# A stack of four graph layers on eight cores: the last recurrent step divided three to one, and the engines' orders rewritten

## The diff under test

Step 19 (part 19) now has three graphs and step 20 (the second part) one, where each had two: the instructions of part 19 are 384 columns wide and those of part 20 are 128. The final two stores hold three graphs and one. The lists of all four engines and the bank numbers are written anew; no step is added or dropped. These steps change engine: AL:0, AM:0, DF:2, DF:20, HW:7, 9, 10 and 16, LO:3, LO:8 and ZD:8 go from VectorE to GpSimd; HW:8, 13 and 17, LO:2, LO:7 and ZD:9 from GpSimd to VectorE; PK:1 and HI:9, 15 and 16 from VectorE to ScalarE; HI:8 and U:14,1 from ScalarE to VectorE. HI is the f16 high part of a new h, LO its low part. Where the diff is cut, whole lines of the lists are left out.

```diff
@@ -52,7 +52,7 @@
 
 
 def graphs_of(s):
-    return range(GB) if s < LAST else range(GB // 2) if s == LAST else range(GB // 2, GB)
+    return range(GB) if s < LAST else range(GB - 1) if s == LAST else range(GB - 1, GB)
 
 
 def part_of(s):
 ORDER = {
     "tensor": """
...
-        S:9@4,5 S:10@6,7 KQ:3@3 U:8@1,0 O:6@2 PT:7@4,5 S:11@6,7 PT1:0@2 O:7@4 O1:0@5 U:9@2,3 PT:8@6,5 S:12@0,1
-        T:18@6 GR:17@4 AG:18@5 GI:17@6 T:19@4 GH:18@0 GR:18@2 AG:19@1 GU:18@7 GI:18@6 AG:20@1 GH:19@0 GR:19@7 GR:20@6
-        GH:20@1 GI:19@7 GI:20@2 GU:19@6 GU:20@3 XT:1@2 PH:3@7 XT:2@3 XT:3@2 XT:4@7
...
+        S:9@6,7 PT:6@0,3 KQ:3@1 S:10@4,5 U:8@2,3 O:6@0 PT:7@6,7 S:11@4,5 PT1:0@0 O:7@6 O1:0@2 PT:8@7,4 U:9@3,5
+        GR:17@3 T:18@7 GU:17@1 GI:17@3 AG:18@0 GH:18@7 T:19@2 GR:18@6 AG:19@3 GU:18@2 GI:18@0 AG:20@3 GR:19@6 GR:20@2
+        GH:19@3 GH:20@7 GI:19@0 GI:20@2 GU:19@6 GU:20@7 XT:1@2 PH:3@3 XT:2@7 XT:3@3 XT:4@2
     """,
     "scalar": """
-        PX PF PK:0 LA:0,0 PQ HT:0,0 PG:0 PG:1 PB KQ:0 PL:0 LA:0,1 PO U:0,0 U:0,1 PL:1 HT:0,1 LA:0,2 LK:0 PW:0 PW:1
...
-        GU:16 T:18 GR:17 AG:18 T:19 GU:17 GN:17 AG:19 GR:18 GU:18 AG:20 XT:0 GN:18 GR:19 GR:20 GN:19 GN:20 GU:19 GU:20
-        XT:1 XT:2 XT:3 XT:4
+        PF PX PK:0 LA:0,0 HT:0,0 PQ PB PK:1 PG:0 PG:1 KQ:0 LA:0,1 PL:0 PO U:0,0 U:0,1 PL:1 HT:0,1 LA:0,2 U:1,0 PW:0
...
+        GN:16 GU:16 GR:17 T:18 HI:16 AG:18 GU:17 T:19 GN:17 AG:19 GR:18 GU:18 XT:0 AG:20 GN:18 GR:19 GR:20 GN:19 GU:19
+        GU:20 GN:20 XT:1 XT:2 XT:3 XT:4
     """,
     "gpsimd": """
-        PC LN:0,0 LN:0,1 LN:0,2 XB:0 XB:1 LN:0,3 PL:0 PL:1 AM:1 NM:0,0 NM:0,1 KB:1,0 KB:1,1 NM:1,0 NM:1,1 NM:2,0
...
-        LN:2,2 LN:1,3 LN:3,1 LA:3,1 DF:1 LO:1 XL:2 LN:2,3 LN:3,2 XL:3 LO:2 J:2 LN:3,3 J:3 LO:5 LO:6 HW:8 LO:7 ZD:9
-        HW:11 ZD:13 HW:13 HW:14 HW:15 LO:15 ZD:17 HW:17 ZD:18 ZD:20 HW:19 HW:20
+        PC LN:0,0 AL:0 AM:0 LN:0,1 LN:0,2 XB:0 XB:1 PL:0 PL:1 LN:0,3 AM:1 NM:0,0 NM:0,1 KB:1,0 KB:1,1 NM:1,0 NM:1,1
...
+        XL:1 LO:0 LN:2,2 LN:1,3 LN:3,1 LA:3,1 DF:1 LO:1 XL:2 LN:2,3 XL:3 LN:3,2 DF:2 J:2 LN:3,3 LO:3 J:3 LO:5 LO:6
+        ZD:8 LO:8 HW:7 HW:9 HW:10 HW:11 ZD:13 HW:14 HW:15 LO:15 HW:16 ZD:17 ZD:18 HW:19 DF:20 ZD:20 HW:20
     """,
     "vector": """
-        LN:0,0 AL:0 AM:0 PK:1 LN:0,1 HT:0,0 PQ LN:0,2 PG:0 PG:1 KQ:0 KB:0,0 KB:0,1 S:0 S:1 PE PW:0 LN:0,3 SM:0 SM:1 PS
...
-        GI:16 AG:17 DF:16 ZD:16 HW:16 HI:16 LO:16 GM:17 AG:18 GI:17 XT:0 DF:17 AG:19 GM:18 GI:18 AG:20 DF:18 GM:19
-        GM:20 GI:19 GI:20 HW:18 DF:19 DF:20 ZD:19 XT:1 XT:2 XT:3 XT:4
+        LN:0,0 HT:0,0 PQ LN:0,1 LN:0,2 PG:0 PG:1 KQ:0 KB:0,0 KB:0,1 S:0 S:1 PW:0 SM:0 LK:1 PE SM:1 LN:0,3 PS HT:0,1
...
+        ZD:16 GM:17 XT:0 LO:16 AG:18 GI:17 DF:17 AG:19 GM:18 GI:18 AG:20 HW:17 DF:18 GM:19 GM:20 GI:19 GI:20 HW:18
+        DF:19 ZD:19 XT:1 XT:2 XT:3 XT:4
     """,
 }
```

More of the change, by code:

```diff
@@ L117 @@
[L117 to L126, removed]
@@ L127 @@
-        GU:14@3 GH:15@6 GR:15@4 GU:15@2 GI:15@3 GR:16@6 GI:16@7 T:17@3 GH:16@6 GH:17@2 AG:17@4 XT:0@3 GU:16@6 GU:17@7
-        T:18@6 GR:17@4 AG:18@5 GI:17@6 T:19@4 GH:18@0 GR:18@2 AG:19@1 GU:18@7 GI:18@6 AG:20@1 GH:19@0 GR:19@7 GR:20@6
-        GH:20@1 GI:19@7 GI:20@2 GU:19@6 GU:20@3 XT:1@2 PH:3@7 XT:2@3 XT:3@2 XT:4@7
+        PH:0@0 PH:1@1 PH:2@0 HT:0,0@1 PB@0 PQ@2 PG:0@1 PG:1@0 KQ:0@2 PO@3 U:0@0,2 S:0@4,5 HT:0,1@3 S:1@0,1 U:1@2,6
+        PW:0@7 U:2@4,2 PS@5 S:2@0,1 S:3@6,7 PW:1@4 HT:0,2@5 KQ:1@3 PW:2@0 PW:3@1 U:3@6,7 PT:0@3,4 KQ:2@5 ADJ:0@4
@@ new lines @@
+        S:4@2,3 O:0@0 PT:1@1,4 S:5@2,3 PT:2@0,1 O:1@4 PW:4@6 S:6@4,5 O:2@1 ADJ:1@0 PT:3@2,3 ADJ:2@4 ADJ:3@5 O:3@2
+        S:7@0,1 U:4@7,4 U:5@6,5 PT:4@2,4 PT:5@6,3 U:6@2,4 S:8@5,6 HT:0,3@3 U:7@7,4 HT:1,0@0 O:4@1 O:5@5 V1:0@0 D1:0@2
+        S:9@6,7 PT:6@0,3 KQ:3@1 S:10@4,5 U:8@2,3 O:6@0 PT:7@6,7 S:11@4,5 PT1:0@0 O:7@6 O1:0@2 PT:8@7,4 U:9@3,5
+        U:10@2,4 S:12@0,1 U:11@3,5 O:8@6 PT:9@7,4 PT:10@0,2 U:12@7,4 S:13@0,1 O:9@2 O:10@6 Z:0@3 S:14@0,1 PT:11@2,6
+        U:13@5,2 O:11@6 H:0@3,6 HT:1,1@0 U:14@1,3 Y:0@6 D1:1@4 V1:1@3 PT:12@2,4 PT:13@5,3 S:15@6,7 HT:1,2@4 O:12@2
@@ new lines @@
+        PT1:1@1 U:15@5,3 HT3:0@2 O1:1@1 O:13@4 AG:0@2 D1:2@1 GH:0@0 GR:0@6 GI:0@1 GU:0@2 V1:2@5 PT:14@4,0 Z:1@6
+        PT:15@7,1 PT1:2@4 O:14@0 O1:2@7 H:1@6,1 O:15@2 T:1@3 Y:1@0 AG:1@1 GH:1@3 GR:1@2 Z:2@1 HT:1,3@0 GI:1@2 GU:1@3
+        D1:3@0 H:2@1,2 V1:3@0 HT3:1@1 Y:2@2 PT1:3@3 AG:2@6 O1:3@3 GR:2@7 T:3@6 GH:2@3 GH:3@0 GI:2@1 AG:3@6 GU:2@3
+        GR:3@0 Z:3@1 GU:3@2 H:3@3,1 HT3:2@2 GI:3@3 Y:3@1 T:4@2 GH:4@0 AG:4@1 AG:5@2 GH:5@3 GR:4@6 GR:5@2 GI:4@3
+        HT3:3@6 GU:4@7 AG:6@6 GI:5@2 GU:5@3 T:7@2 GR:6@6 GI:6@3 GH:6@7 GH:7@2 AG:7@0 GU:6@1 GH:8@7 T:8@3 GU:7@1 AG:8@0
@@ new lines @@
+        GR:7@3 GR:8@6 T:9@3 T:10@0 GI:7@2 GI:8@6 AG:9@3 GU:8@2 AG:10@6 GH:9@7 GH:10@2 GR:9@0 GI:9@6 GI:10@3 GU:9@0
+        T:11@7 GR:10@6 AG:11@1 GU:10@7 GH:11@0 GR:11@1 GU:11@3 T:12@1 T:13@2 GI:11@7 GH:12@3 AG:12@6 GH:13@7 AG:13@2
+        GR:12@1 GI:12@6 GU:12@0 GU:13@1 GI:13@6 T:14@3 GR:13@0 AG:14@1 GH:14@3 T:15@0 T:16@2 GR:14@7 AG:15@6 GI:14@0
+        GU:14@7 AG:16@3 GR:15@2 GI:15@7 GH:15@6 XT:0@2 GU:15@0 GR:16@6 T:17@7 GI:16@3 GH:16@0 GH:17@6 AG:17@7 GU:16@1
+        GR:17@3 T:18@7 GU:17@1 GI:17@3 AG:18@0 GH:18@7 T:19@2 GR:18@6 AG:19@3 GU:18@2 GI:18@0 AG:20@3 GR:19@6 GR:20@2
@@ L130 @@
+        GH:19@3 GH:20@7 GI:19@0 GI:20@2 GU:19@6 GU:20@7 XT:1@2 PH:3@3 XT:2@7 XT:3@3 XT:4@2
     """,
     "scalar": """
-        PX PF PK:0 LA:0,0 PQ HT:0,0 PG:0 PG:1 PB KQ:0 PL:0 LA:0,1 PO U:0,0 U:0,1 PL:1 HT:0,1 LA:0,2 LK:0 PW:0 PW:1
-        U:1,0 U:1,1 PS PW:2 U:2,0 E:0 E:1 KQ:1 HT:0,2 E:2 PW:3 LK:3 KQ:2 E:3 U:3,0 PT:2,0 PT:2,1 E:4 LK:5 PW:4 E:5
-        X1:0 LK:6 U:4,0 LA:0,3 PT:4,0 PT:4,1 PT:5,0 PT:5,1 U:6,1 E:6 HT:1,0 HT:0,3 E:7 V1:0 E:8 PT:6,0 KQ:3 E1:0 LK:9
-        PT:7,0 PT:7,1 LK:10 PT1:0 E:9 E:10 X1:1 LK:11 U:10,1 E:11 LK:12 LA:2,0 E:12 LK:13 Z:0 E:13 X1:2 H:0 U:12,0
@@ L136 @@
[L136 to L140, removed]
@@ L141 @@
-        GU:9 GN:9 GR:10 T:11 GN:10 AG:11 GU:10 GU:11 GR:11 T:12 T:13 AG:12 GN:11 AG:13 GR:12 HI:11 GN:12 GU:12 T:14
-        GU:13 GR:13 AG:14 T:15 T:16 GN:13 GR:14 AG:15 AG:16 GN:14 GU:14 GR:15 GU:15 HI:14 GN:15 GR:16 T:17 AG:17 GN:16
-        GU:16 T:18 GR:17 AG:18 T:19 GU:17 GN:17 AG:19 GR:18 GU:18 AG:20 XT:0 GN:18 GR:19 GR:20 GN:19 GN:20 GU:19 GU:20
-        XT:1 XT:2 XT:3 XT:4
+        PF PX PK:0 LA:0,0 HT:0,0 PQ PB PK:1 PG:0 PG:1 KQ:0 LA:0,1 PL:0 PO U:0,0 U:0,1 PL:1 HT:0,1 LA:0,2 U:1,0 PW:0
@@ new lines @@
+        LK:0 U:1,1 U:2,0 PS E:0 E:1 KQ:1 PW:1 PW:2 HT:0,2 E:2 PW:3 LK:3 KQ:2 E:3 U:3,0 PT:2,0 PT:2,1 E:4 LK:5 PW:4 E:5
+        X1:0 LA:0,3 LK:6 PT:4,0 PT:4,1 PT:5,0 PT:5,1 U:4,0 U:6,1 E:6 HT:0,3 HT:1,0 E:7 V1:0 E:8 PT:6,0 E1:0 KQ:3 LK:9
+        PT:7,0 PT:7,1 LK:10 PT1:0 E:9 E:10 X1:1 LK:11 U:10,1 E:11 LK:12 LA:2,0 E:12 LK:13 Z:0 E:13 X1:2 H:0 PL:2
+        HT:1,1 U:12,0 U:12,1 U:13,0 LK:14 U:13,1 V1:1 PT:12,0 PT:12,1 E1:1 HT:1,2 PT:13,0 PT:13,1 LK:15 PT1:1 N:0
+        HT3:0 E:14 AG:0 E:15 GR:0 LA:2,1 E1:2 GN:0 GU:0 Z:1 PT1:2 V1:2 PT:15,1 HI:0 U:15,1 H:1 X1:3 T:1 AG:1 LA:2,2
@@ new lines @@
+        GR:1 GH:1 Z:2 HT:1,3 GU:1 GN:1 H:2 N:1 E1:3 HT3:1 V1:3 PT1:3 AG:2 T:3 GH:2 GR:2 GH:3 AG:3 LA:2,3 GN:2 GR:3 Z:3
+        GU:2 GU:3 H:3 HI:2 N:2 HT3:2 I:2 T:4 GN:3 AG:4 AG:5 GH:4 GH:5 GR:4 N:3 GR:5 HT3:3 HI:3 I:3 AG:6 GN:4 GN:5 GU:4
+        GU:5 T:7 GR:6 AG:7 HI:4 GU:6 GN:6 T:8 AG:8 GU:7 GR:7 GR:8 T:9 T:10 GN:7 GN:8 GU:8 AG:9 AG:10 GR:9 GN:9 T:11
+        GU:9 AG:11 GR:10 GU:10 HI:7 HI:9 GN:10 GR:11 GU:11 T:12 T:13 AG:12 GN:11 AG:13 GR:12 HI:11 GN:12 GU:12 GU:13
+        T:14 GR:13 AG:14 T:15 GN:13 GR:14 AG:15 T:16 GN:14 GU:14 GR:15 AG:16 HI:14 GN:15 GU:15 GR:16 T:17 HI:15 AG:17
@@ L145 @@
+        GN:16 GU:16 GR:17 T:18 HI:16 AG:18 GU:17 T:19 GN:17 AG:19 GR:18 GU:18 XT:0 AG:20 GN:18 GR:19 GR:20 GN:19 GU:19
+        GU:20 GN:20 XT:1 XT:2 XT:3 XT:4
     """,
     "gpsimd": """
-        PC LN:0,0 LN:0,1 LN:0,2 XB:0 XB:1 LN:0,3 PL:0 PL:1 AM:1 NM:0,0 NM:0,1 KB:1,0 KB:1,1 NM:1,0 NM:1,1 NM:2,0
-        NM:2,1 NM:3,0 NM:3,1 KB:2,0 AM:2 NM:4,0 NM:4,1 KB:2,1 NM:5,0 NM:5,1 LN:1,0 LA:1,0 NM:6,0 NM:6,1 XB:2 AM:3
-        NM:7,0 NM:7,1 AL:1 NM:8,0 NM:8,1 KB:3,0 KB:3,1 XL:0 NM:9,0 NM:9,1 NM:10,0 NM:10,1 LN:2,0 XB:3 NM:11,0 NM:11,1
```

32 lines of the change are left out of this document (17 added, 15 removed).

## The program it belongs to

```python
def _gru_cell(m, h, w_ih, w_hh, b_ih, b_hh):
    gi = m @ w_ih.T + b_ih
    gh = h @ w_hh.T + b_hh
    i_r, i_z, i_n = jnp.split(gi, 3, axis=-1)
    h_r, h_z, h_n = jnp.split(gh, 3, axis=-1)
    r = jax.nn.sigmoid(i_r + h_r)
    z = jax.nn.sigmoid(i_z + h_z)
    n = jnp.tanh(i_n + r * h_n)
    return (1.0 - z) * n + z * h
...
    A = (adj != 0).astype(x.dtype)
    h = x
    for l in range(weight.shape[0]):
        m = jnp.einsum('bnd,de->bne', h, weight[l])
        agg = jnp.einsum('bij,bid->bjd', A, m)
        h = _gru_cell(agg, h, w_ih, w_hh, b_ih, b_hh)
    return h * mask[..., None]
```

## Baseline

| | |
|---|---|
| time, median of 3 runs | 249.39 us (247.78 to 251.5) |
| the profiled execution's own time | 248.04 us |
| its span, slowest core | 246.0 us (cores 243.9 to 246.0) |
| PE (TensorE matmul) busy | 233.2 us, 95% |
| DVE (VectorE) busy | 215.4 us, 88% |
| ACT (ScalarE) busy | 202.8 us, 82% |
| POOL (GpSimd) busy | 128.7 us, 52% |
| chain that ended last | PE 82%, DVE 8%, ACT 4%, issue 3% |

### Its profile

The page is one execution under the profiler, slowest core; times in us unless marked ns, Lnnn a source line. Parts: engine busy times, 40 slices in busy tenths (PEclk is TensorE's granted clock), DMA queues, the critical chain, the costliest instruction groups (busy, mean ns, idle before and its releaser), DMA issues.

```text
span 246.0 us, 5689 instructions; the slowest of 8 cores (243.9 to 246.0 us)
## 1 busy us (share of the span) xinstructions
PE 233.2 (95%) x1689; PEld 160.1 (65%) x1689; DVE 215.4 (88%) x734; ACT 202.8 (82%) x546; POOL 128.7 (52%) x149
## 2 busy tenths in 40 slices
...
GB/s 133 210 235 143 3 0 3 1 1 4 0 4 0 3 3 0 0 3 1 4 0 3 0 1 3 0 3 1 0 3 1 3 0 0 3 0 1 3 43 129
DMA packets 9951, 5.82 MB, mean 24 GB/s; under 512 B 321, under 2 KB 9793, under 8 KB 9922
## 3 DMA queue, kind: packets, MB, share of 16 engines
...
## 4 chain that ended last, share of the span: by engine, by line
PE 82%; DVE 8%; ACT 4%; issue 3%; POOL 1%; DVEq 0%; ACTq 0%; POOLq 0%
PE banks L512 14%; PE banks L514 14%; PE banks L513 14%; PE banks L656 12%; PE banks L645 5%; PE banks L764 3%; PE banks L751 3%; PE banks L524 2%; DVE logit L1328 2%; PE banks L624 2%; PE banks L698 2%; PE banks L533 1%; PE banks L709 1%; PE banks L544 1%; PE banks L588 1%
## 5 line engine op out<-in xcount | busy, mean ns | idle before, releaser
L919 ACT ACTIVATE prob<-prob,negmax 128x128 f32<-128x128 f32 x128 | 49.8, 405 | 0.1
L1134 POOL TENSOR_TENSOR prob<-prob,rowinv 128x512 f32<-128x512 f32 x30 | 34.0, 1152 | 10.2 <-DVE rowinv L1352 10.0
L656 PE MATMUL banks<-u_t,probT 128*128 128x128 f32 x256 | 31.3, 277 | 0.0
L656 PEld LDWEIGHTS banks<-u_t,probT 128*128 128x128 f32 x256 | 30.1, 192 | 1.3 <-DVE probT L1358 0.2
L1328 DVE CUSTOM_DVE_ANT_0 logit<-banks,l_mask_t 128x128 f32<-128x128 f32 x128 | 28.0, 284 | 1.0 <-PE banks L624 1.0
L1182 POOL TENSOR_TENSOR hs_lo<-hs,hs_hi 128x512 f16<-128x512 f32 x10 | 12.5, 1251 | 30.0 <-DVE hs_hi L1506 12.0
L919 ACT ACTIVATION_READ_ACCUMULATOR prob<-prob,negmax 128x1 f32 x128 | 26.1, 204 | 0.0
L512 PE MATMUL banks<-agg_hi_t,wih_hi 128*128 128x512 f16 (+1 forms) x63 | 23.2, 369 | 0.4 <-DVE agg_lo_t L1445 0.4
L512 PE MATMUL banks<-hs_hi,whh_hi 128*128 128x512 f16 (+1 forms) x63 | 23.2, 369 | 0.1
L514 PE MATMUL banks<-hs_hi,whh_lo 128*128 128x512 f16 (+1 forms) x63 | 23.2, 369 | 0.0
L514 PE MATMUL banks<-agg_hi_t,wih_lo 128*128 128x512 f16 (+1 forms) x63 | 23.2, 369 | 0.0
...
## 6 DMA issues: line engine op xcount, KB each, us to landing
...
```

Of the source, the lines that this page charges most:

```text
L656: last = mm(bank_of(st)[:, 0:D], probT[:, b % RPT, cols(h)], u_t[:, b % RU, cols(h)], start=(h == 0), stop=(h == HEADS - 1))
L919: a.activation(prob[:, b % RP, cols(h)], prob[:, b % RP, cols(h)], ACT.Exp, scale=sign, bias=negmax[:, b % RP, h:h + 1], accum_out=rowsum[ ...
L1134: p.tensor_tensor(four(prob[:, b % RP, c]), four(prob[:, b % RP, c]), rowinv[:, b % RP, 4 * half:4 * half + 4].unsqueeze(2) .broadcast_to( ...
```

## On the chip

Slower: a run takes 1.2% more time than it did.

The changed kernel takes 251.62 us (median of 4 runs, 251.37 to 252.43), against 249.1 us (median of 4) for the kernel before. The ratio of the two is 1.0115, with a 95% interval of 1.0065 to 1.0166: slower. The profiled execution took 251.37 us.

A forecast was written before the change was run, and what follows sets the result against it. The prediction took TensorE to bound the kernel nearly everywhere, with gains only from its gaps and the tail: 249.4 - 0.2 (tail) - 0.5 (orders) = 248.7 us, range 246.5 to 250.7.

The forecast's parts named there:

- TensorE bounds the kernel: Nearly everywhere, fully busy in the recurrent stage from 195 us (15.00 of 15.00 us); gain only from gaps and the end.
- The orders give back about 0.5 us of the idle time: New engine lists: of TensorE's 3.6 us of gaps at 24 to 48 us and 0.8 us later, some 0.5 us returns.
- The total of the idle time is what matters: Unstated assumption: TensorE's gaps were counted as sums, 3.6 us at 24 to 48 us and 0.8 us at 132 to 150.
- The tail yields 0.2 us: After the last gates: last h about 0.2 us later, one multiply-add and one transpose fewer give back some 0.4 us.
- The store: End of the span, behind the last multiply-adds: named as following them, with no change in its time counted.
- The strongest way to the other side: Attention or recurrent stage: new lists make TensorE wait for VectorE, a bank or GpSimd; 251.5 us, no chance of its own.
- Within 2%: Whole kernel: time within 2% of the kernel before, chance 0.92; faster or slower by over 2%, 0.04 each.

## Afterwards

### Why the prediction was wrong

The forecast was 248.7 us, 0.7 us faster, in a range of 246.5 to 250.7. Measured were 251.62 us against 249.1, a ratio of 1.0115 (1.0065 to 1.0166). So the direction was wrong and the range too low.

**The main cause** is the rewritten lists. They cost 1.5 us in the recurrent stage on every core (109.05 us, 107.56 before) and, near 40 us, a fall of TensorE's clock worth 1.3 to 1.5 us on five of eight cores, so that the slowest core has both. Two smaller losses lie behind the last gate matmul. Place by place:

1. Near 40 us, 1.3 to 1.5 us on five of eight cores. The new list makes TensorE wait 0.99 and 0.83 us, with 0.6 us between them, for banks that VectorE has still to empty, and on five cores the granted clock then fell from 2.4 to 1.2 GHz for some 3 us. With matmuls that nobody needs repeated in that idle time, no core of the profiled execution fell there, and over all timed ones the cores with a mean clock below 0.98, a rough sign of the fall, went from 11 in 32 to 1 in 32. The time of that kernel was only 0.4 us lower, as its last store took 0.6 us longer on average. By the Trainium skill, page "TensorE: Matmul & The Clock Gate", section "What's actually happening", the monitor behind the clock gate is free-running and doesn't begin with the kernel. That fits what is seen here: cores 0 and 4 of the changed kernel had the same idle times within 0.02 us, and only core 0 fell.
2. Near 150 us, 0.8 us on every core. GpSimd's bias addition was put where it runs against a VectorE product on SBUF data; the product took 1.71 us instead of 0.68. With two neighbours of GpSimd's list exchanged it took 0.66 us, and the last matmul of the recurrent stage came 0.81 us earlier. By the Trainium skill, page "SBUF — State Buffer", section "Terms", VectorE and GpSimd arbitrate for one pair of SBUF ports by an exclusive lock that is held for the whole instruction. The trace agrees: of the two instructions near 150.6 us the later one took 1.71 us, and by itself 0.66.
3. Elsewhere in the recurrent stage, about 0.7 us on every core (108.25 us with the exchange, 107.56 before). A new idle time of 0.17 us near 194 us, ahead of a neighbour sum, is part of it; the rest stays unexplained.
4. From the last gate matmul to the last multiply-add, 0.4 us on every core (4.65 us, 4.25 before). One difference given back from GpSimd to VectorE brought the last new h 0.53 us earlier, but the last multiply-add only 0.03 us, so this part was not repaired.
5. In the last store, 0.7 us on average (3.4 us from the last multiply-add to the end, 2.7 before). This part was not repaired either, and its cause is open.

On the average core the five are about 0.9, 0.8, 0.7, 0.4 and 0.7 us, in all 3.5 us. The mean span of the cores had grown by 3.2 or 3.5 us, depending on which of two chips the kernel before is timed on.

With the idle time filled, the neighbours exchanged and the difference given back, the kernel took 249.64 us, a ratio of 1.0063 (1.0041 to 1.0085) to the kernel before in place of 1.0115. That is on another chip than the single repairs, with the kernel before timed beside it on each.

**Step by step.**

- *TensorE bounds the kernel.* Right. All other losses count only where they reach TensorE or the tail behind it.
- *The orders give back about 0.5 us of the idle time.* Wrong; this is the step that failed. From the first score matmuls to the last attention output the lists gained nothing (108.06 and 108.02 us, on cores whose clock didn't fall), and in the recurrent stage they lost 1.5 us. The step rested on sums over stretches: VectorE is full, work is taken from it, so time comes back. But in the early part ScalarE is full as well, and the new order moved the idle time more than it saved any: the scores of the fourth graph end 2.8 us earlier, and between them and the scores of the fifth TensorE idles 3.2 us, where it had idled 2.0. A sum also doesn't show what a changed order puts side by side.
- *The total of the idle time is what matters.* This was silent in the sum, and wrong. The idle time of TensorE from 25 to 38 us hardly changed (3.5 and 3.6 us). Its pieces did: the last two grew from 0.44 and 0.33 to 0.99 and 0.83 us. On five cores that cost 1.3 to 1.5 us, more than the 0.5 us that the lists were to give back.
- *The tail yields 0.2 us: the last h comes 0.2 us later, one multiply-add and one transpose fewer give back 0.4.* The sizes of GpSimd's instructions were right (estimated 1.00 and 0.45 us at 384 and 128 columns, measured 0.99 and 0.45). Two things were wrong. The sum let GpSimd's chain start as before, but it waits for two VectorE instructions of 384 columns (0.55 us each, where a chain of 256 had 0.42), and started 1.40 us behind the last gate matmul instead of 0.98; so the last h came 0.8 us later, not 0.2. And the tail did not end behind the last h alone: VectorE has twelve multiply-adds there in both kernels, and before they ran without a gap, 3.19 us in all. None of them was saved, so there was no 0.27 us to give back. The last one ended 0.4 us later.
- *The store.* It was taken as unchanged. The stretch from the last multiply-add to the end grew from 2.6 to 2.9 us to 3.2 to 4.2 us, though the last store is half as large. With the division alone and the old lists the stretch was 2.6 to 2.9 us again, so the small size of the store isn't the reason. With the new lists an 8 KB load of instructions starts during it on every core, and in the kernel before on none; the two cores of the changed kernel where that load took 1.6 us or more are the two where the store took 3.5 us or more. Whether the load delays the store, or both wait for something else, was not tested.
- *The strongest way to the other side: the new lists make TensorE wait where it did not, and it ends at 251.5 us.* That is what happened, nearly to the time. The nearness of the number is partly luck, as the forecast knew nothing of the clock or the store. It was put outside the range. The forecast had no row that spoke for 0.5 us of gain over 2 us of loss, and should have given both their share.
- *Within 2%.* Right: the ratio's interval ends at 1.0166.

**What of the change is good.** Nothing of it was faster by itself. The three-to-one division with the old lists was 0.43% slower (0.19 to 0.66%), with a new wait of TensorE of nearly 0.5 us ahead of the last gates, which fits a bank still in use; in the new lists that wait doesn't appear. Two and two with the new lists took 253.2 us and three to one with them 251.62, of which the stretches show 0.6 us. So lists and division fit each other, and neither can be judged with the other's partner.
